# Eight-core graph attention: a ring of four PSUM banks, contiguous first loads, and a reordered low half and input schedule

## What was changed

- Side groups and linear parts of all units take turns in one ring of four banks (`ps_r`); each waits for what held its bank four places earlier (`wait_bank`).
- In units 0 to 6 the order on TensorE is linear 0 and 1, the scores, linear 2 and 3. VectorE's sum of linear 1 moves up with it, ScalarE's high part too.
- The contexts of the unit before stand one side group later.
- The first input and the first weights lie contiguously in HBM; the first two weight blocks are issued by ScalarE's queue, the first input at once by SyncE's. The next input is loaded ahead of the first masks, and of the row table only the first bias early.
- Ten warm-up matmuls instead of eight, and three more after each of the first two chunks of the first side group.
- The next unit's input is taken by ScalarE in side groups 3, 4 and 5, for layer 1 too.
- GpSimd makes the low parts of the next input first, then those of the linear parts 0 and 1, the masks, and the linear parts 2 and 3; the masks of quads 1 and 2 are made a unit later.

```diff
...
@@ -37,12 +37,12 @@
-    GB = 3
+    RING = 4
-    WARM_UP = 8
+    WARM_UP, WARM_BETWEEN = 10, 3
@@ -102,13 +102,29 @@
         return range(NG * len(halves(u)))
+    RING_ORDER = [("g", k) for k in range(NG)] + [("l", b) for b in range(QB)]
+    RING_ORDER_LAST = ([("g", k) for k in range(NG)] + [("l", 0), ("l", 1)] + [("g", k) for k in range(NG, NG + 4)]
+                       + [("l", 2)] + [("g", k) for k in range(NG + 4, 2 * NG)] + [("l", 3)])
+    def ring_order(u):
+        return RING_ORDER_LAST if u == LAST else RING_ORDER
+    def ring_place(u, kind, i):
+        return len(RING_ORDER) * u + ring_order(u).index((kind, i))
+    def ring_holder(place):
+        u = min(place // len(RING_ORDER), LAST)
+        return (u, *ring_order(u)[place - len(RING_ORDER) * u])
     def context_after(u, k):
         if u < 0:
             return []
-        ks = [-1, -1, 1, 2] if u == LAST - 1 else [0, 1, 1, 2] if layer(u) == 1 else [0, 1, 2, NG - 1]
+        ks = [0, 0, 1, 2] if u == LAST - 1 else [1, 1, 2, 2] if layer(u) == 1 else [1, 2, 3, NG - 1]
         return [b for b in range(QB) if ks[b] == k]
@@ -169,19 +185,15 @@
         x_res = sb("x_res", [P, QB, H])
-        ps_g = ctx.enter_context(nc.psum_tensor("ps_g", [P, GB, QB, S], fp32))
+        ps_r = ctx.enter_context(nc.psum_tensor("ps_r", [P, RING, QB, S], fp32))
         ps_u = ctx.enter_context(nc.psum_tensor("ps_u", [P, QB, 2 * S], fp32))
-        ps_h = ctx.enter_context(nc.psum_tensor("ps_h", [P, 512], fp32))
         ps_c = ctx.enter_context(nc.psum_tensor("ps_c", [P, 2, 512], fp32))
         def group_bank(u, k, bs):
-            return ps_g[:, (k + 1) % GB, bs.start:bs.stop, :]
+            return ps_r[:, ring_place(u, "g", k) % RING, bs.start:bs.stop, :]
         def lin_bank(u, b):
-            if b % 2 and u != LAST:
-                return ps_g[:, NG % GB, :, :].rearrange("p b s -> p (b s)")[:, 0:H]
-            return ps_h[:, 0:H]
+            return ps_r[:, ring_place(u, "l", b) % RING, :, :].rearrange("p b s -> p (b s)")[:, 0:H]
...
@@ -314,16 +333,14 @@
         def _(sp):
             def load_sides0(j):
-                side, m = divmod(j, HC)
-                sp.dma_start(raw_w[side][:, :, m * P:(m + 1) * P],
-                             w_side[0, side].rearrange("(c p) n -> p c n", p=P)[:, :, m * P:(m + 1) * P]).then_inc(w0_loaded[j], 16)
+                sp.dma_start(w0_block(j), w0_blocks[j]).then_inc(w0_loaded[j], 16)
             def load_weights(l, kind):
                 if l == 1:
                     sp.wait_ge(w_lo_done, w_steps(0, kind))
-                src = w_side[l, kind] if kind < 2 else w_lin_t[l]
-                sp.dma_start(raw_w[kind], src.rearrange("(c p) n -> p c n", p=P)).then_inc(w_loaded[l, kind], 16)
+                src = w1_side[kind] if kind < 2 else w_lin_t[l]
+                sp.dma_start(raw_w[kind], src.rearrange("p (c n) -> p c n", c=HC)).then_inc(w_loaded[l, kind], 16)
@@ -367,19 +384,19 @@
                 sp.dma_start(out_q[quad(u), :, :, :], y[u % 2][:, :, 0:H]).then_inc(out_stored, 16)
-            load_sides0(0)
             for c in range(HC):
-                sp.dma_start(h32[0][:, c, :], x_t[0, :, c * QS:(c + 1) * QS]).then_inc(x0_loaded[c], 16)
-            for j in range(1, NG):
+                sp.dma_start(h32[0][:, c, :], x0_t[c]).then_inc(x0_loaded[c], 16)
+            for j in range(W0_BY_ACT, NG):
                 load_sides0(j)
             load_weights(0, 2)
-            sp.dma_start(row_tab[:, :, :], rows).then_inc(tab_loaded, 16)
+            load_x(1)
             load_masks(0)
-            load_x(1)
-            sp.dma_start(col_tab[:, :, :], cols).then_inc(col_loaded, 16)
+            sp.dma_start(row_tab[:, 0, :], rows[:, 0, :]).then_inc(bias0_loaded, 16)
             for kind in range(3):
                 load_weights(1, kind)
             load_masks(1)
+            sp.dma_start(row_tab[:, 1:4, :], rows[:, 1:4, :]).then_inc(tab_loaded, 16)
+            sp.dma_start(col_tab[:, :, :], cols).then_inc(col_loaded, 16)
             for u in range(NU):
@@ -412,17 +429,26 @@
                 return pe.matmul(out_ap, a_lo, b_hi, start=False, stop=last)
+            def wait_bank(u, kind, i):
+                place = ring_place(u, kind, i)
+                if place >= RING:
+                    v, held, j = ring_holder(place - RING)
+                    if held == "g":
+                        pe.wait_ge(g_lo_done, NG * v + j + 1)
+                    else:
+                        pe.wait_ge(lin_sum_done, QB * v + j + 1)
+            def keep_warm(times):
+                for _ in range(times):
+                    pe.matmul(ps_c[:, 0, :], warm[:, 0:P], warm[:, :], start=True, stop=True)
             def sides(u, k):
                 l, s = layer(u), u % 2
                 half, side, m = group(u, k)
                 bs = halves(u)[half]
                 cols = slice(bs.start * S, bs.stop * S)
-                if k >= GB:
-                    pe.wait_ge(g_lo_done, NG * u + k - GB + 1)
-                elif k == NG % GB + GB - 1 and u >= 1:
-                    pe.wait_ge(lin_sum_done, QB * u)
+                wait_bank(u, "g", k)
                 if u == 0:
@@ -442,6 +468,8 @@
                             wait_h_lo(pe, u, c)
                         last = pe.matmul(o, a_hi, b_lo, start=False, stop=c == HC - 1)
+                        if k == 0 and c < HC - 1:
+                            keep_warm(WARM_BETWEEN)
                     else:
@@ -450,18 +478,9 @@
             def linear(u, b):
                 l, s = layer(u), u % 2
-                if b == 0:
-                    if before(u, l) == 0:
-                        pe.wait_ge(w_lo_done, w_steps(l, 2))
-                    if u >= 1:
-                        pe.wait_ge(lin_sum_done, QB * (u - 1) + 3)
-                elif u == LAST:
-                    pe.wait_ge(lin_sum_done, QB * u + b)
-                elif b == 1:
-                    pe.wait_ge(g_lo_done, NG * (u + 1))
-                else:
-                    pe.wait_ge(lin_sum_done, QB * u + b - 1)
+                if b == 0 and before(u, l) == 0:
+                    pe.wait_ge(w_lo_done, w_steps(l, 2))
+                wait_bank(u, "l", b)
                 for c in range(HC):
@@ -516,8 +535,7 @@
             pe.wait_ge(warm_set, 1)
-            for _ in range(WARM_UP):
-                pe.matmul(ps_c[:, 0, :], warm[:, 0:P], warm[:, :], start=True, stop=True)
+            keep_warm(WARM_UP)
@@ -525,10 +543,11 @@
                         context(u - 1, b)
                 linear(u, 0)
+                linear(u, 1)
                 for b in range(QB):
                     scores(u, b)
-                for b in range(1, QB):
-                    linear(u, b)
+                linear(u, 2)
+                linear(u, 3)
...
@@ -670,6 +689,8 @@
                                      scale=k_ln[n][:, b:b + 1]).then_inc(act_z_done, 1)
+            for j in range(W0_BY_ACT):
+                act.dma_start(w0_block(j), w0_blocks[j]).then_inc(w0_loaded[j], 16)
             sides0_high(0)
@@ -689,20 +710,15 @@
                         normalise(u - 1, 1)
-                    if is_unit(u + 1, 0) and k >= HC:
+                    if k >= HC:
                         next_input(u + 1, k - HC)
-                    if is_unit(u + 1, 1) and k == NG - 2:
-                        next_input(u + 1, 0)
                 if u == 0:
                     for kind in range(3):
                         weights_high(1, kind)
                 linear_high(u, 0)
-                if is_unit(u + 1, 1):
-                    for c in range(1, HC):
-                        next_input(u + 1, c)
+                linear_high(u, 1)
                 exponentials(u, 0)
                 attention_high(u, 0)
-                linear_high(u, 1)
                 if is_unit(u - 1, 1):
...
@@ -774,8 +791,8 @@
             def linear_sum(u, b):
-                if u == 0 and b == 0:
-                    dve.wait_ge(tab_loaded, 16)
+                if b == 0 and before(u, layer(u)) == 0:
+                    dve.wait_ge(tab_loaded if layer(u) else bias0_loaded, 16)
                 if b == 0 and u >= 1:
@@ -1002,6 +1019,8 @@
                     layer_scale(v, 0)
                     normalise(v, range(QB))
+                linear_sum(u, 1)
+                if is_unit(v, 0):
                     turn_blocks(v, range(QB - 1))
@@ -1016,7 +1035,6 @@
                 if is_unit(v, 1):
                     output_variance(v, 0)
-                linear_sum(u, 1)
                 if is_unit(v, 0):
@@ -1187,8 +1205,8 @@
             for u in range(LAST):
-                if is_unit(u + 1, 0) and quad(u + 1) < NM:
-                    make_masks(quad(u + 1))
+                if u >= 1 and is_unit(u, 0) and quad(u) < NM:
+                    make_masks(quad(u))
                 if is_unit(u - 1, 1):
@@ -1197,23 +1215,17 @@
                     shift_b(u - 1, 1)
                 h_low(u + 1, 0)
-                if is_unit(u + 1, 0):
```

(36 more changed lines are left out.)

## The program it belongs to

```python
def reference(x, adj, W_left, W_right, W_lin, b_lin, ln_a, ln_b):      # shortened
    adj_tri = triu(adj, k=1); diag_mask = triu(adj, k=0) - adj_tri
    h = x
    for l in range(2):
        u_left  = einsum('bih,bjh->bij', h, h @ W_left[l].T) / sqrt(384)
        u_right = einsum('bih,bjh->bij', h, h @ W_right[l].T) / sqrt(384)
        u = u_left * adj_tri + u_left * diag_mask + u_right * swapaxes(adj_tri, 1, 2)
        e = exp(u) * adj
        attention = e / (e.sum(2, keepdims=True) + 1e-10)
        ctx = attention @ (h @ W_lin[l].T + b_lin[l])
        h = relu((ctx - mean) / (std + 1e-3) * ln_a[l] + ln_b[l])
    return layernorm(x + h)
```

## The kernel as it stood

| | us |
|---|---|
| median of the timed runs (240.86 to 242.00) | 241.97 |
| the profiled execution | 240.79 |
| its span on the slowest core | 238.7 |
| spans of the eight cores | 236.3 to 238.7 |
| TensorE matmul busy (1168 instructions) | 212.1 (89%) |
| VectorE busy | 164.9 (69%) |
| ScalarE busy | 115.0 (48%) |
| GpSimd busy | 110.2 (46%) |

### One profiled run, no edit

How to read it: one execution, slowest core, us unless ns; L and a number is a source line. 1 busy time by engine, 2 the same in 40 slices (tenths; PEclk the granted TensorE clock), 3 DMA queues, 4 the chain that set the end, 5 groups by cost and what they waited for, 6 DMA issues and landing times.

```text
span 238.7 us, 3313 instructions; the slowest of 8 cores (236.3 to 238.7 us)
## 1 busy us (share of the span) xinstructions
PE 212.1 (89%) x1168; PEld 185.8 (78%) x1168; DVE 164.9 (69%) x365; ACT 115.0 (48%) x209; POOL 110.2 (46%) x115
## 2 busy tenths in 40 slices
PE   7897978999899979999999899999799899999710
PEld 2486955899788968899788788898788899989600
DVE  2553782459643894449669995359669987999794
ACT  4463723450545615450646078263546278633652
POOL 2004099354310714053419775045328366597672
PEclk9999999999999999999999999999999999999985
DMA  5999820000124002330123003500120080300042
GB/s 126 258 337 294 280 90 2 0 3 1 40 77 151 0 0 77 73 118 0 49 70 104 1 0 120 146 0 0 43 67 24 1 246 22 132 0 3 0 165 99
DMA packets 13664, 19.22 MB, mean 81 GB/s; under 512 B 1744, under 2 KB 11728, under 8 KB 13648
## 3 DMA queue, kind: packets, MB, share of 16 engines
q1 hardware_dynamic: 13648, 19.01, 26.6%
HBM read 12.72 MB, written 3.15 MB: 66 GB/s over the span
## 4 chain that ended last, share of the span: by engine, by line
PE 38%; DVE 28%; POOL 9%; issue 8%; DMA 7%; ACT 4%; SPq 4%; POOLq 0%; DVEq 0%; ACTq 0%
PE ps_g L411 11%; PE ps_g L413 11%; PE ps_g L412 11%; DMA adj_nat<-adj_pair 7%; DVE y L881 4%; DVE den L860 3%; DVE z_t L889 2%; POOL sd L1145 2%; DVE stat_o L926 2%; DVE y L918 2%; DVE g_lo L773 2%; DVE y L896 2%; DVE y L904 2%; POOL h_lo L1129 2%; PE ps_c L411 2%
## 5 line engine op out<-in xcount | busy, mean ns | idle before, releaser
L773 DVE TENSOR_TENSOR g_lo<-ps_g,g_hi 128x512 fp32r<-128x512 f32 (+1 forms) x54 | 34.0, 629 | 47.6 <-ACT g_hi L602 47.5
L411 PE MATMUL ps_g<-h_hi,ws_hi 128*128 128x512 f32 (+1 forms) x144 | 52.9, 367 | 1.4 <-POOL h_lo L1129 1.4
L412 PE MATMUL ps_g<-h_lo,ws_hi 128*128 128x512 f32 (+1 forms) x144 | 52.6, 365 | 0.0
L413 PE MATMUL ps_g<-h_hi,ws_lo 128*128 128x512 f32 (+1 forms) x144 | 52.5, 365 | 0.0
L602 ACT ACTIVATE g_hi<-ps_g 128x512 fp32r<-128x512 f32 (+1 forms) x54 | 29.7, 550 | 43.2 <-PE ps_g L413 40.8
L1134 POOL TENSOR_TENSOR lin_lo<-lin,lin_hi 128x384 fp32r<-128x384 f32 x30 | 29.3, 989 | 37.4 <-ACT lin_hi L612 37.4
L1129 POOL TENSOR_TENSOR h_lo<-h,h_hi 128x512 fp32r<-128x512 f32 x21 | 28.4, 1359 | 34.8 <-ACT h_hi L571 34.8
L411 PEld LDWEIGHTS ps_g<-h_hi,ws_hi 128*128 128x128 f32 x144 | 27.1, 188 | 6.2 <-POOL h_lo L1129 2.6
L411 PE MATMUL ps_u<-g_hi,h_hi 128*128 128x256 f32 x96 | 27.4, 285 | 4.3 <-DVE g_lo L773 4.3
L413 PEld LDWEIGHTS ps_g<-h_hi,ws_lo 128*128 128x128 f32 x144 | 27.1, 188 | 4.6
L412 PEld LDWEIGHTS ps_g<-h_lo,ws_hi 128*128 128x128 f32 x144 | 27.1, 188 | 3.4
(11 more groups left out here) (105 smaller groups left out, 446.0 us busy)
## 6 DMA issues: line engine op xcount, KB each, us to landing
h<-z_t SPq DMA_DIRECT2D x64, 48.0 KB, 1.9
h<-x_t SPq DMA_DIRECT2D x3, 768.0 KB, 8.4
x_res<-x_nat SPq DMA_DIRECT2D x3, 768.0 KB, 6.0
out<-y SPq DMA_DIRECT2D x3, 768.0 KB, 4.1
y<-w_lin_t SPq DMA_DIRECT2D x2, 576.0 KB, 8.5
masks<-adj_pair SPq DMA_DIRECT2D x4, 256.0 KB, 3.9
adj_nat<-adj_pair SPq DMA_DIRECT2D x4, 256.0 KB, 5.1
h<-x_t SPq DMA_DIRECT2D x3, 256.0 KB, 4.9
```

What stands on the lines that cost most here:

```text
L411: pe.matmul(out_ap, a_hi, b_hi, start=first, stop=False)
L412: pe.matmul(out_ap, a_hi, b_lo, start=False, stop=False)
L413: return pe.matmul(out_ap, a_lo, b_hi, start=False, stop=last)
L773: nc.vector.tensor_tensor(g_lo[at], group_bank(u, k, bs), g_hi[at].bitcast(fp32), ALU.subtract).then_inc(g_lo_done, 1)
```

## Timing with the edit

The edit saved 5.2% of the run time.

The changed kernel takes 229.27 us (227.96 to 229.62) against 241.91 us for the kernel before: a ratio of 0.9477, with a 95% interval of 0.9432 to 0.9523, or 12.6 us less. The prediction was 233.0 us, in a range of 229.0 to 238.0.

A forecast was written before the change was run, and what follows sets the result against it. TensorE was taken to set the pace, busy 212.1 of 238.7 us, with only its waits removable. Savings of 5.9 + 3 + 1.4 + 1 = 11.3 us, less 2.3, leave 9: 233.0 us, between 229.0 and 238.0.

The forecast's parts named there:

- the linear sums: TensorE's waits for VectorE's linear sum, 5.9 us, all to go because the ring's banks are free by then.
- the low parts of the side groups: TensorE's 4.3 us of waits for these; linear work ahead of the scores covers most, counted as 3 us.
- GpSimd's low parts: TensorE's 1.4 us wait for the input's low part, removed by making it, and loading the next input, before the masks.
- The start: Unit 0: earlier, contiguous loads could bring group 1's load from 9.6 to 8 us; with warm-up matmuls, counted as 1 us.
- What comes back: 2.3 us taken off the gain for ScalarE's stall in layer 1 and the last unit's chain, which stays.
- ScalarE's stall on the moved blocks: Layer 1's next input is wanted before the block moves land; ScalarE stalls in two units, mostly hidden by four banks.
- the slow outcome: ScalarE's stalls delay VectorE's lows and scores some 4 us in two units, as much in the last: 243.5 us; slower: 0.07.
- the 11.3 counted: Sum of TensorE's expected savings in us: 5.9 + 3 + 1.4 + 1, before 2.3 is taken off.

## Looking back

### Why the prediction was right in its direction and too small

**The cause.** TensorE had matmuls for about 25 us in each unit (one layer of four graphs) and took 26 to 28, since it waited for the other engines between its linear parts, its scores and the next unit's first side groups. The change takes nearly all of those waits away together, and the units take 24.9 to 25.4 us. The ring of four banks, with two linear parts ahead of the scores, is the part without which nothing is gained: the change without it took 240.05 us against 228.93 us with it on the same chip (240.97 us for the kernel before). But it does not do it alone. Counted from the start of unit 1 to the last matmul (193.0 us before, 184.4 after), ring and order added to the kernel before take off 3.4 us, the rest of the change alone 0.1, and both together 8.6. The parts don't add up, because each removes a wait behind which another one stands: with ring and order alone TensorE waits 3.8 us on the profiled core for GpSimd's low parts of the input, and again at the contexts of unit 6. The runs give one order in which the 8.6 us build up: ring and order 3.4 (to 189.6), then contexts one side group later together with the earlier next input 2.5 (to 187.1; these two were not tried apart), then GpSimd's new order 2.8. Within ring and order, with everything else changed, the ring makes 4.3 us (192.9 to 188.6) and the order on TensorE 4.2 (to 184.4).

**Which waits go: right.** The prediction named the linear sums (5.9 us), the low parts of the side groups (4.3, of which it counted 3) and GpSimd's low parts (1.4). After the change 0, 1.0 and 0 us of them are left; the 1.0 us lies in the last unit, as before. That two linear parts ahead of the scores free the scores, and four banks the linear parts, is as the prediction had it: with only the order put back the linear waits stayed away and the scores' came back.

**What they are worth: too small.** It valued each wait at its idle row, 10.3 us in all, and this is the term that was too small. Up to the start of unit 7 TensorE gained 14.5 us (3.3 in unit 0, 11.2 in units 1 to 6, apart from two contexts that only moved to unit 7). For units 1 to 6 the idle rows of the profiled core before add up to some 8.5 us. A restart on the timeline before shows the difference (start, us, line, idle before):

```profile
31.05 0.34 PE L412 MATMUL ps_h<-wl_lo,h_hi 128*128 128x384 f32 x1
31.22 0.34 PE L413 MATMUL ps_h<-wl_hi,h_lo 128*128 128x384 f32 x1
32.61 0.44 PE L411 MATMUL ps_g<-wl_hi,h_hi 128*128 128x384 f32 x1 [1.05 <-DVE lin L784]
32.89 0.34 PE L412 MATMUL ps_g<-wl_lo,h_hi 128*128 128x384 f32 x1
```

Matmuls overlap: one is recorded for 0.34 us, and the next starts 0.17 us after it. The row says 1.05 us, but from 31.22 to 32.89 two starts took 1.67 us instead of 0.34: 1.33 us were lost, 0.28 more than the row. With the twelve waits of units 1 to 6 that is an estimated 3.4 us, a little more than the 2.7 us by which the rows fall short. The Trainium skill (Trainium Kernel Development and Optimization, Performance Expectations) says that matmul busy time is a bad metric for how close a kernel is to its roofline, because matmuls are pipelined. The trace agrees: with eight matmuls more, busy time went from 212.1 to 210.4 us, while the span fell by 11.1 us.

**GpSimd's low parts ahead of the masks: counted at 1.4 us, worth more.** With GpSimd's old order alone put back, TensorE waited 4.4 us for it in four waits, in units 1, 5 and 7, and took 2.8 us longer from unit 1 on; in the kernel before it waited so in unit 1 alone. A faster TensorE runs into waits that the profile before did not show.

**The start: counted at 1 us, worth nothing that shows.** Side group 1 of unit 0 starts at 10.35 us before and 10.33 us after (median of the eight cores). Most of what unit 0 gained lies behind that: from there to the start of unit 1, 23.6 us became 20.7 (median of the cores). With the old first loads and warm-up alone put back, everything from unit 1 on took the same 184.4 us, and unit 1 started at 33.3 us, against 32.9 and 33.1 us with the new loads in two other kernels on the same chip. The timeline of the profiled core after (start, us, engine, line):

```profile
0.80 0.89 ACTq L693 DMA_DIRECT2D z_t<-w_blocks  x2
0.81 1.32 SPq L388 DMA_DIRECT2D h<-x_t  x3
...
6.80 0.47 PE L464 MATMUL ps_r<-h_hi,ws_hi 128*128 128x512 f32 x1 [1.87 <-ACT h_hi L590]
...
8.04 1.50 PE L444 MATMUL ps_c<-warm 128*128 128x512 bf16 x3
```

The first side-group matmul comes at a median of 5.9 us (5.7 before), though two queues issue the first loads by 2.2 us. A likely reason, not tried by itself, is that the 16 DMA engines had little room: on the profiled cores they are 77% busy from 2 to 5 us and full from 6 to 10.6 us after, and 98% busy from 5 to 10 us before. The Trainium skill (Trainium Kernel Development and Optimization, Key Constraints) says that the queues of SyncE, ScalarE and GpSimd run on the same 16 DMA engines, so that issuing from several saves issue time only; this trace agrees, in that no side-group matmul came earlier. On this core TensorE then idled 1.87 us, and its granted clock was 0.50 (1.2 GHz) from 8.0 to 10.6 us, so three inserted warm-up matmuls took 1.50 us, where six other cores needed 0.82.

**What comes back: the size about right, the place wrong.** The prediction took off 2.3 us, above all for ScalarE's stall on the moved blocks. The stall is there, but in one unit and not in two, in unit 2 (ScalarE's timeline after):

```profile
67.25 0.60 ACT L621 ACTIVATE g_hi<-ps_r 128x512 fp32r<-128x512 f32 x1 [1.59 <-PE ps_r L430]
67.78 0.50 ACT L661 ACTIVATE y<-ps_c 128x385 f32<-128x385 f32 x1
69.83 0.81 ACT L597 ACTIVATE h<-h,col_tab 128x512 f32<-128x512 f32 x1 [1.55 <-DMA h<-z_t]
70.73 0.63 ACT L590 ACTIVATE h_hi<-h 128x512 fp32r<-128x512 f32 x1
71.27 0.58 ACT L621 ACTIVATE g_hi<-ps_r 128x512 fp32r<-128x512 f32 x1
```

ScalarE waits 1.55 us for the blocks and takes the next high part late, yet unit 2 is among the shortest (24.9 us). So the slow outcome that the prediction allowed for (this stall delaying VectorE and the scores by some 4 us in each of two units, and as much in the last, 243.5 us) did not come: the stall is 1.55 us once, and no wait of TensorE follows it. (Its delays, added to 241.97 us less the 11.3 counted, would make 242.7 us.) What was given back lies in unit 7: its stretch to the scores grew from 9.0 to 12.6 us, 1.05 us by two contexts that moved in and 2.5 us by three waits and their restarts (TensorE's timeline of the profiled core after):

```profile
185.58 0.42 PE L527 MATMUL ps_c<-lin_hi,p_hi 128*128 128x386 f32 x1 [0.75 <-issue]
186.32 0.44 PE L534 MATMUL ps_c<-lin_hi,p_lo 128*128 128x386 f32 x1 [0.16 <-DVE p_lo L845]
189.06 0.45 PE L428 MATMUL ps_c<-lin_hi,p_hi 128*128 128x386 f32 x1 [0.70 <-ACT y L661]
```

The first starts 0.1 us after ScalarE has made the high part of unit 6's attention (184.85 to 185.48 us), the second waits for its low part by VectorE, and the third for ScalarE to free a bank of the contexts. TensorE reaches them earlier than the other engines can have them ready, since a side group of unit 7 is half as long (128x256 in place of 128x512). This part is read from the traces and was not tried by itself. So 14.5 us gained and 2.5 us given back: TensorE's last matmul ends 12.0 us earlier, where the prediction had 9. That 2.3 and 2.5 us are so close is luck, as they are not the same waits.

### What to carry to other kernels

Value a wait on TensorE from start to start of its matmuls, against the pitch of an undisturbed stretch, and not by its idle row: here the rows of units 1 to 6 showed 8.5 us and 11.2 us were to be had. Set a unit's length against the sum of its matmul pitches first, since that is what all waits together are worth, and then look at what stands behind each: from unit 1 on ring and order alone brought 3.4 us, the rest alone 0.1, both 8.6. An experiment that undoes one part tells whether it is needed; only one that adds it alone tells what it is worth without the others.

### What the runs showed of the hardware that was not expected

On one of the chips every core had a granted clock of 0.81 for 13 to 17 us in unit 0, in all four kernels whose traces were taken there. One window of the run with the old order, with the ring kept (clock and DMA share stand ahead of the last number):

```profile
18.00:22.00 4.00, 4.00 (x17) 3.38 (x17) 2.29 (x3) 2.57 (x5) 3.92 (x4) 0.81 0.67 207
```

The kernel before showed lower mean clocks there too (0.954 to 0.977 on its cores, against 0.967 to 0.987 on another chip), and took 240.75 us there and 240.97 us on the other. In its two traces the changed kernel had no such stretch, nor had the change without ring and order, so the stretch goes with the chip and not with the edits as far as these runs show. In three edited kernels with the stretch, unit 1 began at 32.9 to 33.3 us; in the changed kernel without it at 30.8 and 31.0 us. This fits that a TensorE without waits in unit 0 loses by the stretch what one with waits does not. It is not shown, as neither the changed kernel nor a trace of the kernel before was taken with the stretch.
